# Agent-attention block on eight cores: first query chunk scored during k's convolution, query scores as 64-row tiles, turns of v spread over the agent stage

## What was changed

The query scores use 64-row tiles: a product now takes 64 of the 128 channels and the two heads that lie in them (98 columns), the lower rows' product goes to one score bank and the upper rows' to the other, and a bank holds four heads of two tiles. Chunk 0 is scored during and right after k's convolution; its bias, maxima and sums move forward on VectorE, its exponential on ScalarE. The last four turns of v stand behind agent score chunks 1, 3, 5 and 6 in place of 0 to 3. The exponentials of the agent weights are cut in five parts in both groups in place of four. GpSimd begins the normalisation of q after VectorE has built the agents for q. The statistics' matmuls of v, q and the projection stand one or two chunks earlier, and their bank is released after it has been copied. The bias loads follow the new order.

```diff
-EXP_PARTS = [[(0, 1), (2, 3), (4, 5), (6,)], [(0,), (1, 2), (3, 4), (5, 6)]]
+EXP_PARTS = [[(0,), (1,), (2, 3), (4, 5), (6,)]] * GROUPS
...
-TURN_BEHIND = {c: n for c, n in enumerate(range(TURNS.stop, 2 * CHUNKS))}
+TURN_BEHIND = dict(zip((1, 3, 5, 6), range(TURNS.stop, 2 * CHUNKS)))
...
                 pool.wait_ge(gn_ab.sem, gn_ab.at(i, 1 + GN_Q))
+                pool.wait_ge(m2_ready.sem, m2_ready.at(i, 1))
...
             # ScalarE
                 agent_weights(1, 0)
+                query_weights(0)
                 agent_weights(1, 1)
...
             # VectorE
             def group_means(i, k, sums=GROUP_SUMS):
                 dve.wait_ge(gn_mm.sem, gn_mm.at(i, k))
-                chain(dve.tensor_copy(GS[:, :, :], sums.rearrange("p (t k) -> p t k", t=HALVES)))
+                dve.tensor_copy(GS[:, :, :], sums.rearrange("p (t k) -> p t k", t=HALVES)).then_inc(gn_read.sem, 1)
+                dve.wait_ge(gn_read.sem, gn_read.at(i, k))
                 chain(dve.tensor_tensor(SQ[:, :], GS[:, :, 0], GS[:, :, 0], ALU.mult))
-                dve.tensor_tensor(VAR[:, :], GS[:, :, 1], SQ[:, :], ALU.subtract).then_inc(gn_read.sem, 1)
-                dve.wait_ge(gn_read.sem, gn_read.at(i, k))
+                chain(dve.tensor_tensor(VAR[:, :], GS[:, :, 1], SQ[:, :], ALU.subtract))
...
                 for c in range(CHUNKS):
                     last = conv_stats(i, CV_K + 2 * c, c, KP, ST)
+                    if c == CHUNKS - 2:
+                        add_query_bias(0, (0, 1))
+                add_query_bias(0, (2, 3))
                 norm_coefs(i, GN_K, 1 + GN_K, last, ST)
...
                     if c + 1 < CHUNKS:
                         add_agent_bias(1, c + 1)
+                    if 1 <= c <= SUBS:
+                        query_maxima_of(0, c - 1)
                 agent_maxima(1)
-                add_query_bias(0, (0, 1))
                 weights_turned(1, 0)
-                add_query_bias(0, (2,))
                 weights_turned(1, 1)
-                add_query_bias(0, (3,))
-                query_maxima(0)
+                add_query_bias(1, (0, 1))
                 weights_turned(1, 2)
-                add_query_bias(1, (0,))
+                query_sums_of(0, 0)
+                query_sums_of(0, 1)
                 weights_turned(1, 3)
-                add_query_bias(1, (1,))
+                query_sums_of(0, 2)
+                query_sums_of(0, 3)
+                add_query_bias(1, (2, 3))
+                weights_turned(1, 4)
                 agent_values(0)
-                weights_turned(1, 4)
-                add_query_bias(1, (2,))
                 weights_turned(1, 5)
-                add_query_bias(1, (3,))
+                query_maxima(1)
                 weights_turned(1, 6)
-                query_maxima(1)
-                query_sums(0)
                 agent_values(1)
...
             # TensorE
+                def query_scores(c, pairs):
+
+                    for j in pairs:
+                        u = SUBS * c + 2 * j
...
+                        pe.wait_ge(sc_free.sem, sc_free.at(i, u))
+                        for s in range(2):
+                            n = slice(SUB * (u + s), SUB * (u + s + 1))
+                            for t in range(HALVES):
+                                for g in range(GROUPS):
+                                    rows = slice(2 * HEAD_DIM * g, 2 * HEAD_DIM * (g + 1))
+                                    heads = SC[g][0:SUB, s * HALF_AGENTS:(s + 1) * HALF_AGENTS].rearrange(
+                                        "p (h t a) -> p h t a", h=IN_GROUP, t=HALVES)
+                                    agents = M2[rows, t, IN_GROUP * AGENTS * g:IN_GROUP * AGENTS * (g + 1)]
+                                    last = pe.matmul(heads[:, :, t, :], Q[rows, t, n],
+                                                     agents.rearrange("p (h a) -> p h a", h=IN_GROUP), start=True, stop=True)
+                                    if s == 1 and t == HALVES - 1:
+                                        last.then_inc(sc_full.sem, 1)
...
                 for c in range(CHUNKS):
                     conv(i, CV_Q + 2 * c, 0, x_in(c))
-                    if c == 2:
+                    if c == 1:
                         group_stats(i, 1 + GN_V)
                 for c in range(CHUNKS):
                     conv(i, CV_K + 2 * c, 1, x_in(c))
-                    if c == 2:
+                    if c == 1:
                         group_stats(i, 1 + GN_Q)
+                    if c == CHUNKS - 2:
+                        query_scores(0, (0,))
+                query_scores(0, (1,))
...
-                        last = pe.matmul(heads[:, :, t, :], Q[:, t, SUB * u:SUB * (u + 1)],
-                                             M2[:, t, :].rearrange("p (h a) -> p h a", h=PAIRS), start=True, stop=True)
...
                     turn_query(c, (0, 1))
                     if c + 2 < CHUNKS:
-                        query_scores(c + 2, (0, 1))
+                        query_scores(c + 2, (0,))
...
                         next_v(c)
-                        if c == CHUNKS - 2:
+                        if c == CHUNKS - LAG:
                             group_stats(i, gn_p(True))
```

More of the change, by code:

```diff
@@ L284, in attention_block @@
         sc_full = Count(sem("score_bank_full"), TILES)
-        sc_free = Count(sem("score_bank_read"), TILES, 2)
+        sc_free = Count(sem("score_bank_read"), TILES)
         tr_full = Count(sem("turn_bank_full"), TR_PER)
@@ L319, in query_slots @@
         def query_slots(c):
-            j = 2 - 2 * (c % 2)
+            j = 0 if c and c % 2 == 0 else 2
             return BIAS[0:SUB, j:j + 2, :].rearrange("p j m -> p (j m)")[:, 0:TABLE]
@@ L428, in agent_bias @@
                     if n < 4:
-                        sp.wait_ge(sc_free.sem, sc_free.at(i, 0))
+                        sp.wait_ge(sc_free.sem, sc_free.at(i, SUBS * (n // 2)))
                     else:
@@ L434, in query_bias @@
                 def query_bias(c):
-                    if c < 2:
-                        sp.wait_ge(unit_free.sem, unit_free.at(i, UNITS - 2 * IN_GROUP * (1 - c)))
+                    if c == 0:
+                        sp.wait_ge(sc_free.sem, sc_free.at(i, 0))
+                    elif c < 3:
+                        sp.wait_ge(unit_free.sem, unit_free.at(i, UNITS - 2 * IN_GROUP * (2 - c)))
                     else:
@@ L465, in rows @@
                                          vg_loaded[n % 2].sem, 16)
-                for n in range(4):
+                query_bias(0)
+                for n in range(2):
                     agent_bias(n)
@@ L471, in image @@
                 store_v()
-                for c in range(CHUNKS):
-                    sp.wait_ge(cv_full.sem, cv_full.at(i, CV_K + 2 * (c + 1)))
-                    load_x(min(i + 1, B - 1), c)
+                for n in range(2, 4):
+                    agent_bias(n)
                 for n in range(4, BLOCKS):
                     agent_bias(n)
-                for c in range(2):
+                    if n >= BLOCKS - CHUNKS:
+                        c = n - (BLOCKS - CHUNKS)
+                        sp.wait_ge(cv_full.sem, cv_full.at(i, CV_K + 2 * (c + 1)))
+                        load_x(min(i + 1, B - 1), c)
+                for c in (1, 2):
                     query_bias(c)
@@ L483, in image @@
                 for c in range(2, CHUNKS):
-                    query_bias(c)
+                    if c > 2:
+                        query_bias(c)
                     for n, unit in enumerate(DW_UNITS):
@@ L675, in image @@
                 weights_turned(0, 0)
+                agent_weights(0, 2)
                 weights_turned(0, 1)
-                agent_weights(0, 2)
                 weights_turned(0, 2)
+                agent_weights(0, 3)
                 weights_turned(0, 3)
-                agent_weights(0, 3)
-                for c in range(4, CHUNKS):
-                    weights_turned(0, c)
+                weights_turned(0, 4)
+                agent_weights(0, 4)
+                weights_turned(0, 5)
+                weights_turned(0, 6)
                 agent_weights(1, 0)
+                query_weights(0)
                 agent_weights(1, 1)
@@ L692, in image @@
                 weights_turned(1, 4)
-                query_weights(0)
+                agent_weights(1, 4)
                 weights_turned(1, 5)
@@ L775, in _ @@
         def _(dve):
-            dve.sem_inc(sc_free.sem, 2)
             dve.sem_inc(unit_free.sem, UNIT_BANKS)
@@ L881, in depthwise, with add_query_bias, query_part, query_maxima_of @@
                     ins.then_inc(dw_dve.sem, 1)
+                def add_query_bias(c, tiles):
+                    for s in tiles:
+                        n = SUBS * c + s
+                        dve.wait_ge(sc_full.sem, sc_full.at(i, n + 1))
+                        if s == 0:
+                            if c == 0:
+                                dve.wait_ge(tr_full.sem, tr_full.at(i, 0))
```

(60 more changed lines are left out.)

## What the kernel has to compute

```python
xn = _gn(x)
q, k, v = (gn(conv1x1(xn, w), gw, gb) for w, gw, gb in (q's, k's, v's))
at = mean of q over 8x8 cells                        # 49 agents per head
agent_attn = softmax(at * scale @ kh.T + pb1 + pb2)  # over N
agent_v = agent_attn @ vh                            # 49 x 32 per head
q_attn = softmax(qh * scale @ at.T + ab1 + ab2)      # over the 49 agents
xo = q_attn @ agent_v + depthwise3x3(v) + dwc_b
return x + gn(conv1x1(xo, p_w), p_gw, p_gb)
```

## Baseline

| | |
|---|---|
| median of 3 runs | 1050.02 us (1049.43 to 1056.99) |
| profiled execution, its own time | 1054.63 us |
| its span, slowest core (core 2) | 1052.9 us |
| TensorE (PE) busy | 954.3 us, 91% |
| VectorE (DVE) busy | 621.7 us, 59% |
| ScalarE (ACT) busy | 478.7 us, 45% |
| GpSimd (POOL) busy | 385.6 us, 37% |
| mean granted TensorE clock, core 2 | 0.817 of full |
| granted clock in three stretches of one image | 0.77 (379 to 390 us), 0.50 (396 to 419 us), 0.81 (457 to 486 us) |

### Its profile

How to read it: one execution, slowest core, us unless ns; L and a number is a source line. 1 busy time by engine, 2 the same in 40 slices (tenths; PEclk the granted TensorE clock), 3 DMA queues, 4 the chain that set the end, 5 groups by cost and what they waited for, 6 DMA issues and landing times.

```text
span 1052.9 us, 16401 instructions; the slowest of 8 cores (1038.5 to 1052.9 us)
## 1 busy us (share of the span) xinstructions
PE 954.3 (91%) x6368; PEld 539.7 (51%) x6368; DVE 621.7 (59%) x1393; ACT 478.7 (45%) x855; POOL 385.6 (37%) x228
## 2 busy tenths in 40 slices
PE   7999989798999879799999899979999998979992
PEld 3544446655454445655544444755554443665541
DVE  0437654588429954569426985549633995455645
ACT  4632343454636333445445344535643634344454
POOL 1312200365814500246741620138570540036680
PEclk9988865798999965777899885668799986578896
DMA  9943552364515673353531585256350677236523
GB/s 271 357 174 84 165 149 82 81 159 111 137 44 171 178 237 101 83 137 76 141 97 51 182 240 162 73 125 149 81 158 1 192 199 213 85 81 159 131 55 122
DMA packets 59726, 144.58 MB, mean 137 GB/s; under 512 B 6064, under 2 KB 44720, under 8 KB 58496
## 3 DMA queue, kind: packets, MB, share of 16 engines
q1 hardware_dynamic: 59648, 143.52, 48.6%
HBM read 106.01 MB, written 37.49 MB: 136 GB/s over the span
## 4 chain that ended last, share of the span: by engine, by line
PE 69%; DVE 21%; ACT 3%; POOL 3%; issue 2%; DMA 1%; ACTq 0%; SPq 0%; DVEq 0%; POOLq 0%
PE conv L1134 20%; PE sum L1288 9%; PE score L1221 9%; PE turn L1188 7%; DVE sb_chunk_stats L794 4%; PE turn L1269 4%; PE sum L1177 3%; PE conv L1202 3%; PE turn L1154 3%; PE score L1177 3%; PE sum L1307 2%; DVE sb_chunk_stats_of_v L794 2%; POOL sb_scores L557 2%; DVE sb_pooled_q L888 1%; DVE sb_agents_for_q L903 1%
## 5 line engine op out<-in xcount | busy, mean ns | idle before, releaser
L1134 PE MATMUL conv<-sb_x_norm,sb_weights 128*128 128x448 f32 x672 | 280.4, 579 | 0.0
L1134 PEld LDWEIGHTS conv<-sb_x_norm,sb_weights 128*128 128x128 f32 x672 | 135.6, 203 | 134.2 <-issue 132.2
L551 POOL TENSOR_TENSOR sb_scores<-sb_scores,sb_query_maxima 112x1568 f32<-112x1568 f32 x28 | 80.0, 2857 | 313.3 <-DVE sb_query_maxima L1008 313.3
L607 ACT COPY sb_k_then_projection<-conv 128x448 f32<-128x448 f32 x112 | 59.6, 532 | 183.4 <-PE conv L1134 183.4
L1001 DVE TENSOR_TENSOR sb_scores<-score,sb_bias 112x392 f32<-112x392 f32 x112 | 61.4, 564 | 124.7 <-PE score L1221 75.3
L1288 PE MATMUL sum<-sb_v_by_position,sb_depthwise_diagonals 128*32 128x440 f32 (+1 forms) x1056 | 116.3, 590 | 0.0
L557 POOL TENSOR_TENSOR sb_scores<-sb_scores,sb_query_sums 112x1568 f32<-112x1568 f32 x28 | 80.0, 2857 | 97.5 <-DVE sb_query_sums L964 97.5
L577 POOL TENSOR_TENSOR sb_v_by_position<-sb_v_by_position 128x440 f32<-128x440 f32 (+1 forms) x96 | 108.5, 1130 | 10.9 <-POOL sb_v_by_position L577 0.9
L1221 PE MATMUL score<-sb_agents_for_q,sb_q 128*112 128x196 f32 x448 | 111.2, 398 | 0.3 <-DVE sb_scores L1001 0.3
L1221 PEld LDWEIGHTS score<-sb_agents_for_q,sb_q 128*112 128x112 f32 x448 | 88.5, 215 | 20.3 <-issue 16.3
L1269 PE MATMUL turn<-sb_constants,sb_scores 112*113 112x112 f32 x448 | 65.3, 298 | 35.5 <-POOL sb_scores L557 22.0
(11 more groups left out here) (102 smaller groups left out, 1267.7 us busy)
## 6 DMA issues: line engine op xcount, KB each, us to landing
sb_v_by_position<-v_rows SPq DMA_DIRECT2D x132, 224.0 KB, 5.1
sb_bias<-agent_bias_table SPq DMA_DIRECT2D x56, 448.0 KB, 4.9
sb_bias<-query_bias_table SPq DMA_DIRECT2D x28, 686.0 KB, 7.4
sb_x_norm<-x SPq DMA_DIRECT2D x35, 448.0 KB, 8.6
v_rows<-sb_v_padded SPq DMA_DIRECT2D x32, 406.0 KB, 6.5
out<-sb_k_then_projection SPq DMA_DIRECT2D x28, 448.0 KB, 2.9
sb_scores<-x SPq DMA_DIRECT2D x21, 448.0 KB, 4.7
agent_bias_table<-sb_q SPq DMA_DIRECT2D x7, 448.0 KB, 15.3
```

The lines of the kernel that those rows point to most:

```text
L551: pool.tensor_tensor(t2, t2, QM[0:SUB, c % 2, :].unsqueeze(2).broadcast_to([SUB, SUBS * HEADS, AGENTS]), ALU.subtract).then_inc(q_sub.sem, 1)
L1134: last = pe.matmul(CV[(n + t) % 2][:, 0:CHUNK], WT[:, j, k, t * P:(t + 1) * P], rhs(k), start=(k == 0), stop=(k == HALVES - 1))
```

## On the chip

New time over old: 0.9548, so faster.

The changed kernel took 1007.98 us, the median of 4 runs, against 1053.51 us of the kernel before beside it: ratio 0.9548, 95% interval 0.9469 to 0.9626, about 48 us less by the ratio. Ratios go by runs in which neither die was granted clearly less clock than the other, so a ratio can differ from that of the medians, and where too few such runs were left an experiment has a median and no ratio.

The account below looks back on a forecast made before the run. It took TensorE, busy 91% of the span, to bound the kernel. The terms summed as 1050 - 50 - 20 - 7 - 4 + 12 = 981, stated as 984 us because VectorE is close to full in one loop turn; range 955 to 1020.

Parts of the forecast that it names:

- the tiles: Query scores on TensorE: upper and lower rows working together cut 111.2 us of busy time to 0.55, a gain of 50 us.
- the rest of the sum: Gains of 20, 7 and 4 us from waits on query weights, variance and first exponential part, less 12 us against.
- The sum for the other side: Query scores: row tiles do not overlap, 896 records take 180 us in place of 111; kernel near 1088 us; slower: 0.03.
- the 12 us counted against the change: Chunk 0's bias additions delay k's statistics, its exponential delays the second group's second part, channel statistics' wait stays: 12 us together.
- the exponentials' parts: Agent weights: a single chunk as first exponential part takes about 4 of TensorE's 9.7 us wait on it.
- TensorE is busy 91% and carries the chain nearly everywhere: Whole span, where the change acts: shortening TensorE's work or its waits shortens the kernel.
- the waits that would go: TensorE's waits for first scaled query weights at the loop's start (20 of 22.0 us) and on the variance (7 of 9.7).
- The forecast's guard: On ScalarE, chunk 0's exponential stands ahead of the second group's second part: a loss of about 2 us an image.

## Afterwards

### Why the prediction was right and where it was wrong

Forecast were 984 us, 955 to 1020, faster with 0.93. Measured were 1007.98 us, ratio 0.9548 (0.9469 to 0.9626): about 48 us in place of 66. Direction and range held; the shares did not, and that the range held is in part luck: the tiles brought far less than their 50 us, and the new order more than the 19 us that the rest of the sum came to. (The sum for the other side, 1088 us with row tiles that do not overlap, leaves out the 12 us counted against the change; with them it is 1100.)

**The main cause.** Most of the gain is the order of the work around TensorE's short waits, not the faster products. With everything but the 64-row tiles the kernel took 0.9652 of the time before, 36 us of gain; with the tiles alone 0.9923, 8 us. The time of a kernel also depends on how long its slowest core is granted 0.81 of the clock, which differs from core to core of one run. On cores with equally much time at that level the changed kernel is 40 to 46 us faster than the one before, the kernel with all but the tiles 36 to 41 us, and the tiles on top of that give 1 to 7 us. Of the order, the statistics' part (the bank of the group norms' sums released after the copy, the sums' matmuls earlier, GpSimd's normalisation of q behind the agents) gives 22 to 26 us; alone it took 1017.51 us against 1046.17, ratio 0.9734 (0.9646 to 0.9823). Moving chunk 0 of the query scores into k's convolution gives 12 to 15 us; its medians were 1032.05 and 1046.17, with one run of four at 1011.46. The turns of v and the exponentials' parts were not tried alone.

**Wrong by far: the tiles, 50 us forecast.** The step to their busy time was sound: 67.4 us in place of 111.2 (99.9 with full rows in the new order, at a higher clock), and 98.4 when the row halves ran one after the other, which shows that overlap makes the difference. The step from busy time to the end time failed. "TensorE is busy 91% and carries the chain nearly everywhere" is an average, and the chain of the kernel before already said less:

```profile
PE 69%; DVE 21%; ACT 3%; POOL 3%; issue 2%; DMA 1%; ACTq 0%; SPq 0%; DVEq 0%; POOLq 0%
```

At full clock a pair of tiles took 1.01 us in place of 1.52 in the loop, but from the first image's first depthwise products to the last convolution of the loop's sixth turn it was 69.15 us with the tiles and 69.93 us without, since the chain there runs over VectorE's maxima, sums and statistics for 28 to 29 us. Chunk 0's scores lie in k's convolution, where VectorE sets the end too. With the tiles alone on the kernel before, TensorE's idle time rose from 98.6 to 113.5 us.

**Right: the waits that would go.** TensorE's wait for the first scaled query weights, at the start of the chunks' loop, fell from 22.0 to 0.8 us (20 forecast), that behind the variance, at the loop's third turn, from 9.7 to 1.5 us (7 forecast).

**Wrong: what a wait is worth.** The sum priced a wait at its own length and left the clock as it was. Before, both waits were followed by stretches at half clock (0.50 from 186 to 196 us, 0.52 from 230 to 237 us of the first image); after, the loop ran at 1.00 from 172 to 289 us. Releasing the statistics' bank after the copy alone shortened the loop's stretch from 73.9 to 70.0 us at the same products, 2 us of it because turns and scores behind the wait no longer ran at half clock (1.86 and 2.60 us in place of 1.02 and 1.51). Over the kernel that step took TensorE's wait from 9.7 to 3.3 us, and cores with equally much time at 0.81 were 7 to 12 us faster.

**Missed: GpSimd's order.** The step is part of the change and was not priced. VectorE's small instructions that build the agents, six an image, took 25.7 us in four images while GpSimd normalised q, and 5.3 us once GpSimd waited for them; the stage from the first copy of q to the agent scores fell from 53.8 to 48.2 us in the first image. With that line alone the kernel's median was 1035.76 us against 1046.88, and cores with equally much time at 0.81 were 12 to 18 us faster, the most of any single step.

**Half right: the exponentials' parts.** The exponentials of the agent weights were cut in five parts in place of four, and a gain of 4 us was forecast from a shorter first part. That part took 1.42 us in place of 2.17 in the first image's chain, which is 3 us for four images (an estimate). But TensorE's whole wait at the turns of the agent weights rose from 9.7 to 18.3 us. The forecast's guard, that query chunk 0's exponential stands ahead of the agent weights, was not the reason: with it moved back the wait was 17.4 us and the ratio 0.9531 (0.9511 to 0.9552), no measured difference. Nor were the five parts: with chunk 0's scores moved into k's convolution alone, and the old four parts, the wait was 22.7 us. So the rise comes with that move. That it comes because TensorE no longer has chunk 0's scores to do between these turns is argued, not shown.

**What stays open.** Why the tiles bring so little outside the stretch above. Part of it may be the clock: on the kernel before they raised TensorE's time at half clock from 213 to 240 us (means of eight cores), in the new order from 176 to 188 us, and with the row halves one after the other it was 207 us. What idle time leads to that was not followed. Nor is it shown what gives a core more or less time at 0.81, and whether a kernel's order has a part in it. The three steps of the statistics' part gave 6, 7 to 12 and 12 to 18 us alone and 22 to 26 us together. In the first image the stage up to the agent scores took 50.3 us with the sums' matmuls earlier, 48.2 us with GpSimd's wait and 48.2 us with all three, so these two savings overlap; the rest of the difference was not followed.

### What to carry to other kernels

Before pricing a faster product by its share of busy time, follow the chain stage by stage: where it runs over another engine, the saving becomes idle time. Where cores of one run differ in granted clock, compare kernels on cores with the same share of it, before a few runs' medians are put down to a change. Price a short wait of TensorE by itself and by the slower products behind it, and look for it at the ends of small statistics: release a bank as soon as it is copied. Look for tiny VectorE instructions that take many times their usual duration; if a long GpSimd instruction runs beside them, make it start later.

### What was not expected of the hardware

- A VectorE instruction on 32x98 values took 2.71 us beside a long GpSimd instruction and 0.20 us without it.
- TensorE's busy time on the same products differed by 5% between two cores of one execution (871.2 and 915.2 us, with the statistics' part), by the granted clock: one never had 0.81, the other for 244 us.
- Cores of one run of the changed kernel, all with the same work, took 960.8 to 1001.4 us, with mean granted clocks of 0.902 to 0.834; of the kernel before 1038.5 to 1052.9 us. The level of 0.81 came and went by image, and cores 2 and 3 were spared it while cores 0 and 1 of the same die had it for some 250 us.
- 64-row products with their halves in turn (98.4 us busy) cost about what full-row products cost (99.9 us), though they are twice as many; at full clock a pair of tiles took 1.43 against 1.52 us.
